# A mixture-of-experts layer's last stage: the second token half's shared GEMM moved ahead of the first half's, its row sums made per token tile inside the up projection

### What is the reference?

```
h      = x @ down_w + down_b                                    # 2048 -> 1024
out    = sum over the 2 chosen experts of gate_k * expert_k(h)  # (gelu(gelu(h)@w1+b1))@w2+b2
out   += sum over k, e of gate_k * (the constant row of an expert that the token did not choose)
out   += 0.1 * (gelu(gelu(h) @ shared_w1) @ shared_w2 + shared_b2)
out    = out @ up_w + up_b                                      # 1024 -> 2048
out   += gelu(x) @ core_w + core_b
x      = layernorm(x + out)
```

### What does the change do?

The shared GEMM of the second half runs first, and its eight banks are evicted times 0.1 to f32 (`shs`). The first half follows at once: shared GEMM, constant rows, identity matmuls (now all of one bank together), eviction to `moeT`, up tiles 0 to 13. The second half's combines stand in VectorE's order behind up tiles 9 to 12. Its constant rows and identity matmuls are done per token tile (`sums`), 16 matmuls of 128 columns into two banks each: tile 0 ahead of up tile 14, tiles 1 to 3 ahead of up tile 16; VectorE scales each bank by 0.1 and adds `shs` (`moe_sum`, two instructions per token tile). `coef` and the second half's `moeT` lie elsewhere. The order of all DMA issues is as before.

```diff
@@ -360,7 +360,7 @@
         return slot[place[0]][:, place[1] * 4096:(place[1] + 1) * 4096]
 
 
-    coef = slot["C0"][0:17, 4096:5120]
+    coef = sml[0:17, 224:736].bitcast(BF16)
     R32 = rC[0:17, 0:1024]
     accb = landing
 
@@ -371,7 +371,29 @@
         return msl((ti % 4) * 1024, 1024)
 
     def moeT(th, lc):
-        return slot["C0"][:, th * 4096 + lc * 512:th * 4096 + (lc + 1) * 512]
+        if th:
+            return slot["D"][:, 4096 + lc * 512:4096 + (lc + 1) * 512]
+        return slot["C0"][:, lc * 512:(lc + 1) * 512]
+
+    def shs(lc):
+        if lc < 4:
+            return rC[:, 2048 + lc * 512:2048 + (lc + 1) * 512]
+        return rS[:, (lc - 4) * 512:(lc - 3) * 512]
+
+    def by_tile(a, k):
+        return a.rearrange("p (l n) -> p l n", n=512)[:, :, k * 128:(k + 1) * 128]
+
+    def moe1(k, h):
+        return by_tile(slot["D"][:, 4096 + h * 2048:4096 + (h + 1) * 2048], k)
+
+    def shs1(k, h):
+        return by_tile(rS[:, 0:2048] if h else rC[:, 2048:4096], k)
+
+    def up_bank(nu):
+        return nu - 14 if nu in (14, 15) else nu % 8
+
+    def acc_bank(k, h):
+        return (6, 2, 4, 6)[k] + h
 
     def stat(ti, a, n):
         return rB[:, ti * 64 + a:ti * 64 + a + n]
@@ -935,51 +957,75 @@
             emptied[7] = (s_cf, 1)
 
 
-            for th in range(2):
-                for lc in range(8):
-                    w, ld = HALF[SW2, lc // 4]
-                    if th:
-                        e.wait_ge(s_md if lc % 2 else s_ma, lc // 2 + 1)
-                    elif lc < 3:
-                        e.wait_ge(s_u, (NU - (NU - 1 - lc) % 3))
-                    else:
-                        e.wait_ge(*emptied[lc])
-                    wait_load(ld[(lc % 4) // 2])
-                    for hc in range(8):
-                        a = ((lc % 4) // 2) * 2048 + hc * 256 + (lc % 2) * 128
-                        if lc == 0 and th == 0:
-                            e.wait_ge(s_us, 16)
-                        mm(e, bank[lc][:], w[:, a:a + 128], Us(th, hc),
-                           hc == 0, False)
-                if th == 0:
-                    e.wait_ge(s_rrc, 1)
-                for lc in range(8):
-                    mm(e, bank[lc][:], Rr[0:17, lc * 128:(lc + 1) * 128],
-                       coef[:, th * 512:(th + 1) * 512], False, False)
+            def shared(th, lc):
+                w, ld = HALF[SW2, lc // 4]
+                wait_load(ld[(lc % 4) // 2])
+                for hc in range(8):
+                    a = ((lc % 4) // 2) * 2048 + hc * 256 + (lc % 2) * 128
+                    t = mm(e, bank[lc][:], w[:, a:a + 128], Us(th, hc),
+                           hc == 0, th == 1 and hc == 7)
+                return t
+
+            e.wait_ge(s_us, 16)
+            for lc in range(8):
+                if lc < 3:
+                    e.wait_ge(s_u, (NU - (NU - 1 - lc) % 3))
+                else:
+                    e.wait_ge(*emptied[lc])
+                shared(1, lc).then_inc(s_sh, 1)
+            for lc in range(8):
+                e.wait_ge(s_md if lc % 2 else s_ma, lc // 2 + 1)
+                shared(0, lc)
+            e.wait_ge(s_rrc, 1)
+            for lc in range(8):
+                mm(e, bank[lc][:], Rr[0:17, lc * 128:(lc + 1) * 128],
+                   coef[:, 0:512], False, False)
                 for k in range(4):
-                    e.wait_ge(s_cb, 4 * th + k + 1)
-                    for lc in range(8):
-                        t = mm(e, bank[lc][:, k * 128:(k + 1) * 128],
-                               accb[k][:, lc * 128:(lc + 1) * 128], idb, False, k == 3)
-                        if k == 3 or lc == 7:
-                            t.then_inc(s_cm, 1)
-
+                    e.wait_ge(s_cb, k + 1)
+                    t = mm(e, bank[lc][:, k * 128:(k + 1) * 128],
+                           accb[k][:, lc * 128:(lc + 1) * 128], idb, False, k == 3)
+                t.then_inc(s_cm, 1)
+                emptied[lc] = (s_md if lc % 2 else s_ma, 4 + lc // 2 + 1)
+
+
+            def sums(k):
+                e.wait_ge(s_cb, 5 + k)
+                for h in range(2):
+                    b = acc_bank(k, h)
+                    e.wait_ge(*emptied[b])
+                    for j in range(4):
+                        lc = 4 * h + j
+                        o = bank[b][:, j * 128:(j + 1) * 128]
+                        mm(e, o, Rr[0:17, lc * 128:(lc + 1) * 128],
+                           coef[:, 512 + k * 128:512 + (k + 1) * 128],
+                           j == 0, False, True)
+                        t = mm(e, o, accb[k][:, lc * 128:(lc + 1) * 128], idb,
+                               False, j == 3, True)
+                    t.then_inc(s_cm, 1)
+                    emptied[b] = (s_md, 8 + 2 * k + h + 1)
 
             for nu in range(32):
                 oq, ti = (nu // 4, nu % 4) if nu < 16 else (nu % 4, nu // 4)
                 th, k = ti // 4, ti % 4
-                b = nu % 8
+                if nu == 14:
+                    sums(0)
+                elif nu == 16:
+                    for i in (1, 2, 3):
+                        sums(i)
+                b = up_bank(nu)
                 w, ld = HALF[UP0 + oq // 2, oq % 2]
-                if nu < 8:
-                    e.wait_ge(s_md if b % 2 else s_ma, 4 + b // 2 + 1)
-                else:
-                    e.wait_ge(s_up, nu - 7)
+                e.wait_ge(*emptied[b])
+                if th and oq == 0:
+                    e.wait_ge(s_md, 8 + 2 * k + 2)
                 wait_load(ld[0])
                 wait_load(ld[1])
                 for lc in range(8):
+                    if nu == 0:
+                        e.wait_ge(s_md if lc % 2 else s_ma, 4 + lc // 2 + 1)
                     t = mm(e, bank[b][:], moeT(th, lc)[:, k * 128:(k + 1) * 128],
                            w[:, lc * 512:(lc + 1) * 512], lc == 0, lc == 7)
                 t.then_inc(s_um, 1)
+                emptied[b] = (s_up, nu + 1)
 
 
         e.wait_ge(s_flag, 1)
@@ -1163,18 +1209,16 @@
             act(e, glo(ti), glo(ti), AF.Copy,
                 scale=gat[:, ti:ti + 1]).then_inc(s_ca, 1)
 
+        for lc in (0, 2, 4, 6):
+            e.wait_ge(s_sh, 16 + lc + 1 if lc < 4 else 24)
+            act(e, shs(lc), bank[lc][:], AF.Copy, scale=0.1).then_inc(s_ma, 1)
         for ti in range(4):
             low(ti)
-        for th in range(2):
-            for lc in (0, 2, 4, 6):
-                e.wait_ge(s_cm, 11 * th + 3 + lc + 1)
-                act(e, moeT(th, lc), bank[lc][:], AF.Copy,
-                    scale=0.1).then_inc(s_ma, 1)
-            if th == 0:
-                for ti in range(4, 8):
-                    low(ti)
-
-        e.wait_ge(s_cb, 8)
+        for lc in (0, 2, 4, 6):
+            e.wait_ge(s_cm, lc + 1)
+            act(e, moeT(0, lc), bank[lc][:], AF.Copy, scale=0.1).then_inc(s_ma, 1)
+        for ti in range(4, 8):
+            low(ti)
 
         def root(ti):
             e.wait_ge(s_fa, ti + 1)
@@ -1548,6 +1592,9 @@
         e.wait_ge(s_ct, 1)
         e.wait_ge(s_g2, NY)
         e.tensor_copy(coef, bankh[7][0:17, :]).then_inc(s_cf, 1)
+        for lc in (1, 3, 5, 7):
+            e.wait_ge(s_sh, 16 + lc + 1 if lc < 4 else 24)
+            ts(e, shs(lc), bank[lc][:], 0.1, None, ALU.mult).then_inc(s_md, 1)
         e.wait_ge(s_rr, 144)
         e.tensor_copy(Rr[0:17, :], R32).then_inc(s_rrc, 1)
 
@@ -1557,20 +1604,22 @@
             e.wait_ge(s_ghi[b], 16 * (ti // 4 + 1))
             if ti >= 4:
 
-                e.wait_ge(s_cm, b + 1 if b < 3 else 11)
+                e.wait_ge(s_cm, 8)
             stt(e, accb[b], ghi(ti), gat[:, 8 + ti:9 + ti], glo(ti),
                 ALU.mult, ALU.add).then_inc(s_cb, 1)
 
         for ti in range(4):
             combine(ti)
-        for th in range(2):
-            for lc in (1, 3, 5, 7):
-                e.wait_ge(s_cm, 11 * th + 3 + lc + 1)
-                ts(e, moeT(th, lc), bank[lc][:], 0.1, None,
-                   ALU.mult).then_inc(s_md, 1)
-            if th == 0:
-                for ti in range(4, 8):
-                    combine(ti)
+        for lc in (1, 3, 5, 7):
+            e.wait_ge(s_cm, lc + 1)
+            ts(e, moeT(0, lc), bank[lc][:], 0.1, None, ALU.mult).then_inc(s_md, 1)
+
+        def moe_sum(k):
+            for h in range(2):
+                e.wait_ge(s_cm, 8 + 2 * k + h + 1)
+                src = bank[acc_bank(k, h)][:].rearrange("p (l n) -> p l n", n=128)
+                stt(e, moe1(k, h), src, 0.1, shs1(k, h), ALU.mult,
+                    ALU.add).then_inc(s_md, 1)
 
 
         def stats_of(nu, ti, oq):
@@ -1601,7 +1650,14 @@
                 ti, oq = up_at(nu)
                 y = y2(ti // 4, oq, ti % 4)
                 e.wait_ge(s_um, nu + 1)
-                tt(e, y, y, bank[nu % 8][:], ALU.add).then_inc(s_up, 1)
+                tt(e, y, y, bank[up_bank(nu)][:], ALU.add).then_inc(s_up, 1)
+                if 9 <= nu < 13:
+                    combine(nu - 5)
+                elif nu == 13:
```

(4 more changed lines are left out.)

### What does the profiler show before the change?

How to read it: one execution, slowest core, us unless ns; L and a number is a source line. 1 busy time by engine, 2 the same in 40 slices (tenths; PEclk the granted TensorE clock), 3 DMA queues, 4 the chain that set the end, 5 groups by cost and what they waited for, 6 DMA issues and landing times.

```text
span 1143.1 us, 19460 instructions; the slowest of 8 cores (1130.7 to 1143.1 us)
## 1 busy us (share of the span) xinstructions
PE 1043.7 (91%) x7106; PEld 584.0 (51%) x7106; DVE 426.3 (37%) x677; ACT 279.1 (24%) x488; POOL 231.4 (20%) x324
## 2 busy tenths in 40 slices
PE   4899999999999989899889969988999998896996
PEld 1344444333434434446668746644657777653442
DVE  0243343645667885204531211221122221122486
ACT  0110033343232334345521101111111111112225
POOL 8010130102001121432213212211222222225000
PEclk9899999999999999999999989999999998998998
DMA  9999999999999999999999999999999999999916
GB/s 137 170 174 165 148 190 133 131 126 157 163 151 135 199 165 130 194 208 167 164 186 161 164 190 164 211 167 205 200 199 226 199 209 220 222 203 290 188 56 244
DMA packets 98710, 203.19 MB, mean 178 GB/s; under 512 B 7537, under 2 KB 12401, under 8 KB 98610
## 3 DMA queue, kind: packets, MB, share of 16 engines
q0 software_dynamic: 77824, 163.60, 89.3%
q1 hardware_dynamic: 20786, 38.25, 11.1%
HBM read 308.51 MB, written 44.30 MB: 309 GB/s over the span
## 4 chain that ended last, share of the span: by engine, by line
PE 65%; DMA 22%; issue 5%; DVE 3%; ACT 2%; POOL 1%; another core or an unknown queue 1%; ACTq 0%; DVEq 0%; POOLq 0%; SPq 0%
PE bk L155 63%; DMA rC<-wts 8%; DMA rE<-wts 5%; DMA rD<-wts 3%; DMA rS<-wts 3%; DMA rA<-x 2%; DMA ms<-x 2%; DVE rA L163 1%; PE bk L849 1%; ACT rB L159 1%; PE bk L777 1%; ACT ms L159 0%; DVE ms L163 0%; DVE rA L1492 0%
## 5 line engine op out<-in xcount | busy, mean ns | idle before, releaser
L159 ACT ACTIVATE rC<-bk,sml 128x192 bf16<-128x192 f32 (+3 forms) x160 | 76.8, 481 | 380.2 <-PE bk L155 378.8
L155 PE MATMUL bk<-rC 128*128 128x512 bf16 (+5 forms) x928 | 155.6, 325 | 10.9 <-DMA rC<-wts 9.2
L155 PE MATMUL bk<-rD,rB 128*128 128x128 bf16 x2048 | 122.3, 222 | 11.5 <-DMA rD<-wts 9.5
L155 PEld LDWEIGHTS bk<-rD,rB 128*128 128x128 bf16 x2048 | 119.1, 100 | 17.4 <-issue 16.0
L155 PEld LDWEIGHTS bk<-rC 128*128 128x128 bf16 (+1 forms) x928 | 87.3, 99 | 73.5 <-issue 24.6
L163 DVE TENSOR_TENSOR rA<-rA,bk 128x512 f32<-128x512 f32 x64 | 43.9, 687 | 180.1 <-PE bk L155 179.6
L155 PE MATMUL bk<-rE,rC 128*128 128x512 bf16 (+1 forms) x424 | 95.4, 379 | 6.0 <-DMA rE<-wts 2.7
L155 PE MATMUL bk<-rC,rE 128*128 128x192 bf16 (+3 forms) x608 | 82.6, 293 | 4.9 <-DMA rE<-wts 4.9
L155 PE MATMUL bk<-rD,rA 128*128 128x512 bf16 x256 | 63.1, 399 | 18.5 <-DMA rA<-x 18.5
L155 PEld LDWEIGHTS bk<-rC,rE 128*128 128x128 bf16 x608 | 55.5, 98 | 29.0 <-issue 6.6
L155 PEld LDWEIGHTS bk<-rE,rC 128*128 128x128 bf16 (+1 forms) x424 | 41.2, 99 | 56.0 <-issue 11.3
(11 more groups left out here) (153 smaller groups left out, 1259.4 us busy)
## 6 DMA issues: line engine op xcount, KB each, us to landing
rE<-wts POOLq DMA_DIRECT2D x62, 512.0 KB
rC<-wts POOLq DMA_DIRECT2D x62, 512.0 KB, 23.7
rD<-wts POOLq DMA_DIRECT2D x32, 512.0 KB, 28.9
wb<-wts POOLq DMA_DIRECT2D x32, 512.0 KB, 74.8
rS<-wts POOLq DMA_DIRECT2D x30, 512.0 KB, 34.7
rA<-x POOLq DMA_DIRECT2D x16, 512.0 KB, 49.2
yd<-ms SPq DMA_DIRECT2D x16, 512.0 KB, 9.4
out<-rA SPq DMA_DIRECT2D x32, 256.0 KB, 2.6
```

Source lines behind the costliest of these rows:

```text
L155: return e.matmul(o, lt, r, start=a, stop=z, skip_group_check=skip)
L159: return e.activation(o, i, f, **kw)
```

### What were the times without the change?

| what | value |
|---|---|
| time, median of 3 runs | 1138.17 us (1138.11 to 1143.2) |
| span of the profiled execution, slowest core (core 1) | 1143.1 us |
| the profiled execution's own time | 1143.2 us |
| other cores | 1130.7 to 1141.5 us |
| median of cores 0 to 3; 4 to 7 | 1140.8 us; 1132.9 us |
| TensorE busy | 1043.7 us, 91% |
| VectorE busy | 426.3 us, 37% |
| ScalarE busy | 279.1 us, 24% |
| mean granted TensorE clock, core 1 | 0.973 |

### Did it help?

New time over old: 1.0072, so slower.

| | before | changed |
|---|---|---|
| median time, 7 runs each in turn | 1141.56 us | 1149.9 us |
| ratio, 95% interval | 1 | 1.0072 (1.0044 to 1.0101) |
| span of the profiled execution, slowest core | 1143.1 us | 1153.5 us |
| that execution's own time | 1143.2 us | 1155.32 us |
| other cores | 1130.7 to 1141.5 us | 1143.7 to 1151.3 us |

The change makes the kernel slower by 0.72%, 8.2 us. Medians take in all runs, disturbed ones too; the ratio is of undisturbed ones. TensorE is busy for 13.4 us more, with almost the same number of matmuls (7130 instead of 7106).

A forecast was written before the change was run, and what follows sets the result against it. In the last stage, TensorE's own chain and the landing of the up weights were taken to bound the up start. The terms -2.5 +3.9 +2 +1 gave about +4 us, so 1142 us, in 1136 to 1146.5.

The forecast's parts named there:

- Up starts when its weights land: Start of the up GEMM, last stage: 7.3 us earlier on core 1, nothing on core 5; -2.5 us for the typical slowest core.
- TensorE's own chain: TensorE's work ahead of the up start: about 16 us shorter, then some 9 us idle before up.
- The moved sums: Second half's 32 identity matmuls and as many bias matmuls, moved from ahead of the up start to behind it: 3.9 us added.
- The clock behind the wait for the weights: First up matmuls after TensorE's idle time run slower, as 32 did after 4.28 us idle: 2 us added.
- VectorE, forecast at 1 us at the end: End of the stage: VectorE, already busy, takes over four combines and eight sums, an estimated 10 us; 1 us added.
- The strongest way to the other side: Every run's slowest core has 7.3 us of weight slack, clock holds, VectorE keeps up: 3.4 us gained, 1134.8 us; no chance given.

### Why was the prediction too low?

The main cause of the loss is the alternation in the second half's sums. There a matmul with the 17 constant rows as weights is followed by one with 128 rows of weights (a combined tile, turned by the identity), 64 matmuls in all. Each starts 160 ns after the last at the full clock and 217 ns at the half one, and the clock falls to the half one during them. So they take 11.76 us on the slowest core. With the constant rows padded to 128 rows the same 64 took 3.57 us, the clock stayed up, and the whole loss went: ratio to the kernel before 1.0006 (0.9983 to 1.0029) instead of 1.0072 (1.0044 to 1.0101), as far as these intervals tell. The alternation alone, put into the kernel before, gave 1.0078 (1.0045 to 1.0110).

Point by point:

- **Up starts when its weights land: right.** The forecast was that 14 us less of shared GEMM on the path would bring up forward by only about 2.5 us, as the weights' transfers didn't move. On seven of the eight cores TensorE then waited 3.7 to 9.9 us for them, on the slowest 0.2 us; in the mean up started 2.6 us earlier in its stage. The forecast of TensorE's own chain, 16 us shorter and then idle for 9, was too large: it ended 9.6 us earlier in the mean, with 7.0 us of wait left. As the weights ended last, this moved nothing.
- **The moved sums, forecast at 3.9 us, took 11.76: this is the step that failed.** The forecast took 1.96 us for 32 identity matmuls, and as much for as many constant-row matmuls. The 1.96 us was measured in one run of matmuls that all have 128 rows of weights; the change interleaves the two kinds, 64 switches. The number of matmuls and their columns were right, their neighbours were not looked at. In the padded kernel the forecast's figure holds (3.57 us).
- **The clock behind the wait for the weights, forecast at 2 us: the size was right, on the slowest core by luck.** In the mean over the cores the first 64 up matmuls took 1.9 us more, on seven of them behind a wait of 3.7 to 9.9 us. On the slowest they took 16.19 us instead of 13.97, 2.2 us more, but there the wait was only 0.2 us. Its clock had fallen 2.3 us ahead of up, with TensorE busy in the first half's sums, which alternate between 17 and 128 rows too. Whether the alternation took it down there was not tested by itself. In the padded kernel the core that waited least, 1.15 us, started up at the full clock and took 13.97 us.
- **A second fall of the clock was missed.** It went to 0.50 during the sums, and the 16 matmuls behind them took 5.45 us instead of 3.62: 1.8 us, besides the 217 ns spacing within the sums.
- **VectorE, forecast at 1 us at the end: about right.** The stretch from the last matmul to the end grew by 0.6 us in the mean. TensorE never waited for VectorE; where VectorE was short of work, it was waiting for the slow sums.
- **The sum.** On the slowest core 11.76 + 2.2 + 1.8 = 15.8 us were added behind the up start; in the mean over the cores it was 15.3. The forecast had 3.9 + 2 + 1. The term mis-sized by 7.9 us, and the 1.8 us behind it, are more than the whole timed loss of 8.2 us. Of the distance from the forecast 1142 us to the measured 1149.9, some 3 us is the kernel before itself: the forecast stood on the 1138.17 us of its first three runs, and over all seven its median is 1141.56 us.
- **The strongest way to the other side** was a slowest core with 7.3 us of slack over the weights in every run and a clock that holds. The slowest core did gain 6.1 us at its up start (1076.96 to 1070.90), and lost it more than twice over.

What the change is worth without the alternation: the padded kernel starts up 3.5 us earlier and needs 5.5 us more from there, 3.6 for the sums and 1.9 for the clock. So the reordering gains nothing that the timing resolves (1.0006, 0.9983 to 1.0029) even when cured; the time that it takes off TensorE's chain turns into a wait for the weights, and what it moves behind them is paid in full.

The Trainium skill ("TensorE: Matmul & The Clock Gate", section "LDWEIGHTS (loading the stationary operand)") says that a load's time goes with its columns and not its rows. The trace agrees within 5 ns: in the second half's sums a load took 91 ns for 17 rows and 96 ns for 128 at the full clock. So the rows cost next to nothing by themselves; what costs is that neighbours differ. The Trainium skill's same page, section "The mechanism", says that TensorE pulls loads ahead of running matmuls where row groups don't conflict or where the load goes to a background buffer. Between weights of 128 rows each the runs show such an overlap: in the padded kernel a load starts 2 ns after the matmul ahead of it, and the next matmul 56 ns after that one, sooner than a load's 98 ns. Between 17 and 128 rows the load starts only 154 ns after the matmul ahead of it, 4 ns before its own. So at a switch no load is pulled ahead; what holds it back, no run here shows.

### What carries over to other kernels?

Cost a matmul by its neighbours: count the places where the number of weight rows changes, and take a spacing from rows with the same alternation; where there is none, put equal kinds in runs, or pad the short ones with zero rows, which cost no more time here. Only 17 rows against 128 was measured. When work leaves TensorE's chain, look up what ends last then: here the weights' landing, so that the gain was 2.6 us of 14, and what was put behind that point counted in full. A TensorE that shows as fully busy can still lose its clock: here it did so on all eight cores during small matmuls that started 160 ns apart, and not where they started 56 ns apart. So read the granted clock, not the busy share.

### What did the runs show of the hardware that was not expected?

- 128-column matmuls whose weights alternate between 17 and 128 rows start 160 ns apart at 2.4 GHz and 217 ns at 1.2 GHz; with 128 rows throughout, 56 ns at 2.4 GHz. One switch costs 104 ns at 2.4 GHz, also when there is one in four. For 128 columns the Trainium skill ("TensorE: Matmul & The Clock Gate", section "Back-to-back issue gap") gives about 81 ns sustained; here 48 matmuls in a row, each with its own weights of 128 rows, went at 56 ns, and the measurement decides.
- TensorE's granted clock fell from 1.00 to 0.50 while it was 100% busy by the profile, in the second half's sums: on the slowest core at 1106.1 us, when the 8.7 us before held only such alternating matmuls and 16 up matmuls. It happened on all eight cores. In the padded kernel, in the same place, it stayed at 1.00 on all eight.
- During the gathers TensorE stalled on some cores in the middle of a GEMM whose operands had long been there, for example on the changed kernel's slowest core (timeline):

```profile
1050.52 1.24 PE L155 MATMUL bk<-rD 128*128 128x512 bf16 x5
...
1052.94 0.38 PE L155 MATMUL bk<-rD 128*128 128x512 bf16 x1 [1.18 <-issue]
...
1055.14 0.58 PE L155 MATMUL bk<-rD 128*128 128x512 bf16 x1 [1.82 <-issue]
...
1056.60 8.10 PE L155 MATMUL bk<-rD 128*128 128x512 bf16 x25 [0.88 <-issue]
```

  The profile names nothing that it waited for. The DMA engines moved 328 GB/s from 1050.5 to 1056.6 us. This was not followed up, since all but 0.2 us of it lay ahead of the weights' landing; its cause stays open.
